# A recommendation tower on one core: Gram steps placed apart, one more table by one-hot products, the last chunk turned on the chip

**Trace summary.** The page is one execution under the profiler, slowest core; times in us unless marked ns, Lnnn a source line. Parts: engine busy times, 40 slices in busy tenths (PEclk is TensorE's granted clock), DMA queues, the critical chain, the costliest instruction groups (busy, mean ns, idle before and its releaser), DMA issues.

```text
span 388.5 us, 14097 instructions
## 1 busy us (share of the span) xinstructions
PE 325.2 (84%) x6128; PEld 300.9 (77%) x6128; DVE 223.5 (58%) x655; ACT 188.1 (48%) x282; POOL 263.9 (68%) x283
## 2 busy tenths in 40 slices
PE   0875888877989898989899798979899798987756
PEld 0765786767989797978799698968799697977745
DVE  1999869645854694557467385547466574503011
ACT  2346563714655464536445464535455463546122
POOL 5777677777777777777777777777777777760020
PEclk9999899955999999999999899998999998999699
DMA  7998633554345443653264434543265435420130
GB/s 177 241 243 247 199 86 76 128 140 105 92 108 128 122 109 72 146 138 82 79 146 136 96 88 104 136 115 84 80 142 141 102 79 113 122 58 3 33 84 0
DMA packets 44639, 44.48 MB, mean 114 GB/s; under 512 B 28738, under 2 KB 34326, under 8 KB 44577
## 3 DMA queue, kind: packets, MB, share of 16 engines
q1 hardware_dynamic: 34350, 25.23, 26.8%
q0 software_dynamic: 8832, 18.00, 18.3%
q10 hardware_dynamic: 1394, 0.35, 0.4%
HBM read 38.01 MB, written 5.55 MB: 112 GB/s over the span
## 4 chain that ended last, share of the span: by engine, by line
PE 70%; DVE 10%; issue 9%; DMA 7%; ACT 3%; SPq 1%; ACTq 0%; DVEq 0%
PE et_ps L528 30%; PE g_ps L547 14%; PE m_ps L504 12%; PE et_ps L520 7%; DVE one_hot L444 7%; PE m_ps L571 5%; DMA et<-tbl_in 4%; PE m_ps L580 1%; DMA gram_rows<-gram 1%; DMA idb<-ids_one_hot 1%; DVE table_lo L433 1%; ACT et L367 1%; DMA zt_raw<-gram_rows 1%; DVE w_lo L429 1%; DVE w_hi L427 1%
## 5 line engine op out<-in xcount | busy, mean ns | idle before, releaser
L325 POOL DMA_INDIRECT rows<-tbl_in,idx x272 | 260.8, 959 | 86.4 <-issue 77.2
L444 DVE TENSOR_SCALAR one_hot<-idb,first_row 125x256 fp32r<-125x256 int32 x576 | 181.5, 385 | 73.5 <-PE et_ps L528 39.5
L528 PE MATMUL et_ps<-one_hot,table_hi 125*128 125x256 f32 x576 | 156.5, 306 | 21.5 <-DVE one_hot L444 17.6
L528 PE MATMUL et_ps<-one_hot,table_lo 125*128 125x256 f32 x576 | 148.3, 291 | 0.0
L528 PEld LDWEIGHTS et_ps<-one_hot,table_hi 125*128 125x128 f32 x576 | 115.1, 200 | 27.2 <-issue 15.9
L528 PEld LDWEIGHTS et_ps<-one_hot,table_lo 125*128 125x128 f32 x576 | 115.4, 200 | 0.1
L367 ACT COPY et<-et_ps 128x384 f32<-128x384 f32 (+1 forms) x80 | 86.5, 1085 | 41.7 <-PE et_ps L520 39.9
L547 PE MATMUL g_ps<-et 128*27 128x26 f32 x4096 | 58.6, 196 | 29.7 <-issue 22.1
L547 PEld LDWEIGHTS g_ps<-et 128*27 128x27 f32 x4096 | 47.9, 107 | 41.3 <-issue 34.5
L359 ACT COPY et<-et_ps 128x256 f32<-128x256 f32 (+1 forms) x80 | 44.3, 675 | 39.4 <-PE et_ps L528 39.4
L380 ACT COPY gram<-g_ps 128x416 f32<-128x416 f32 x32 | 28.5, 889 | 66.6 <-PE g_ps L547 66.6
(11 more groups left out here) (44 smaller groups left out, 215.8 us busy)
## 6 DMA issues: line engine op xcount, KB each, us to landing
idb<-ids_one_hot SPq DMA_DIRECT2D x32, 256.0 KB
gram_rows<-gram SPq DMA_DIRECT2D x30, 169.0 KB
rows<-tbl_in,idx POOLq DMA_INDIRECT x272
et<-tbl_in SPq DMA_DIRECT2D x6, 448.0 KB
xt<-dense_t SPq DMA_DIRECT2D x8, 128.0 KB
idb<-ids_one_hot SPq DMA_DIRECT2D x8, 128.0 KB
raw<-tbl_in SPq DMA_DIRECT2D x2, 448.0 KB
zt_raw<-gram_rows SPq DMA_DIRECT2D x15, 48.0 KB
```

Source lines behind the costliest of these rows:

```text
L325: nc.gpsimd.indirect_dma_start(out=rows[:, i % ROW_RING, n, :], out_offset=None, in_=tables[GATHERED[k]], in_offset=bass.IndirectOffsetOnA ...
L444: nc.vector.tensor_scalar(one_hot[0:KP, at % OH_RING, :], idb[0:KP, pair % ID_RING, n % 2, :], first_row[0:KP, 0:1], float(k), ALU.subtrac ...
L528: last = nc.tensor.matmul(ps[:, n % 2 * CH:(n % 2 + 1) * CH], part[0:KP, n, k, :], one_hot[0:KP, at % OH_RING, :], start=k == 0 and part i ...
```

**Old kernel.**

| what | before |
|---|---|
| median of 3 runs | 390.92 us (387.18 to 391.35) |
| profiled execution | 390.34 us, span 388.5 us, mean granted clock 0.952 |
| PE / DVE / ACT / POOL busy | 325.2 / 223.5 / 188.1 / 263.9 us |
| PE's waits: Gram matmuls, for issue alone | 22.1 us, 18 times, longest 2.2 |
| PE's waits: one-hot matmuls, for VectorE's one-hots | 17.6 us, 7 times, longest 10.7 |
| POOL's waits: gathers, for PE's transposes | 7.3 us, 18 times, longest 2.1 |
| DVE busy from 10 to 40 us | 10.0 us in each 10 us |
| second layer (M) starts | at 209.15 and, three phases later, at 340.27 us |

**Reference program.**

```python
e = jnp.stack([tbl_f[ids[:, f]] for f in 0..25], axis=1)        # 2048 x 26 x 128, float32
sd = jnp.einsum('bfd,bd->bf', e, dense)                         # dense: 2048 x 128
ss = jnp.einsum('bfd,bgd->bfg', e, e)
z = concatenate([dense, sd, ss[:, iu, ju]], axis=1)             # pairs above the diagonal
h = concatenate([z, dense], axis=1)                             # 607 columns
h = maximum(h @ W_top1 + b_top1, 0)                             # 512
h = maximum(h @ W_top2 + b_top2, 0)                             # 256
y = h @ W_top3                                                  # 1
```

**Patch.** Table 17 joins the one-hot tables (ten, with OH_RING 12 for 14 and five staging buffers for six); the sixteen gathered tables take four slots of four. The plans are written anew, with other steps between the Gram steps, and with five one-hot steps of the next chunk for four. The dense split follows K0 and has a semaphore of its own; the weights are loaded after the ninth table and split at the first Gram steps. The last chunk's z does not go through DRAM: TensorE turns the Gram columns (A), ScalarE and VectorE copy them into order, TensorE turns them back (V).

```diff
-ONE_HOT = (1, 3, 4, 5, 6, 10, 12, 14, 16)
+ONE_HOT = (1, 3, 4, 5, 6, 10, 12, 14, 16, 17)
...
 PHASE = (
-    "O4 Z0 Z1 G4 G5 G6 G7 X0 Z2 W0 T0 O5 K0 T1 D0 D1 O6 K1 D2 D3 T2 D4 D5 O7 K2 T3 D6 D7 D8 O8 T4 M0 G0 "
-    "G1 G2 G3 T5 O0 T6 Y0 O1 T7 O2 T8 O3 T9").split()
+    "O5 Z0 Z1 G4 X0 G5 T0 O6 G6 Z2 K0 O7 G7 W0 T1 K1 O8 D0 D1 D2 T2 D3 D4 D5 O9 T3 D6 D7 D8 K2 G0 O0 G1 "
+    "M0 G2 T4 Y0 G3 O1 T5 O2 O3 T6 O4 T7").split()
 LAST = (
-    "O4 Z0 Z1 G4 G5 G6 G7 X0 Z2 W0 T0 O5 K0 T1 D0 D1 O6 K1 D2 D3 T2 D4 D5 O7 K2 T3 D6 D7 D8 O8 T4 M0 G0 "
-    "G1 G2 G3 T5 Y0 T6 z0 z1 x0 k0 z2 T7 k1 k2 T8 T9").split()
+    "O5 Z0 Z1 G4 X0 G5 T0 O6 G6 Z2 K0 O7 G7 W0 T1 K1 O8 D0 D1 D2 T2 D3 D4 D5 O9 T3 D6 D7 D8 K2 G0 T4 G1 "
+    "M0 G2 T5 Y0 G3 z0 z1 x0 k0 z2 k1 k2 T6 T7 m0").split()
 TAIL = (
-    "G4 G5 G6 G7 W0 M0 Y0 D0 D1 D2 D3 D4 D5 D6 D7 D8 x0 z0 k0 z1 k1 z2 k2 m0 y0").split()
-AHEAD = 4
+    "G4 Y0 G5 G6 x0 G7 A0 A1 A2 A3 V0 A4 A5 z0 V1 A6 z1 k0 V2 z2 k1 k2 m0 y0").split()
+AHEAD = 5
...
-SIZES = (4, 4, 3, 3, 3)
+SIZES = (4, 4, 4, 4)
...
-OH_RING = 14
+OH_RING = 12
 ROW_RING = 6
-STAGES = 6
+STAGES = 5
...
-            sp.wait_ge(table_lo_done, 5)
+            sp.wait_ge(table_lo_done, 9)
             sp.dma_start(w1_raw[0], w1_dense[0:D, :]).then_inc(w_in[0], 16)
...
-                wait(dve, h1_sums, 2 * c)
+                wait(dve, x_used, c)
...
-                    if c == 1 and n < KZ + 2:
-                        split_weights(n)
+                if kind == "G" and c == 0 and n < 4:
+                    for k in ((0, 1), (2,), (3,), (4,))[n]:
+                        split_weights(k)
...
+                if kind == "A":
+
+                    pe.wait_ge(g_copied, NCH * G_BANKS)
+                    if n >= ET_BANKS:
+                        await_turned(pe, n - ET_BANKS)
+                    for k, i in enumerate(LAST_GROUPS[n][0]):
+                        last = nc.tensor.transpose(et_ps[n % ET_BANKS][0:GROUPS, k * 128:(k + 1) * 128],
+                                                   gram[:, i * GROUPS:(i + 1) * GROUPS], ident[:, :])
+                    last.then_inc(a_done, 1)
+                if kind == "V":
+                    await_turned(pe, LAST_OF_PART[n])
+                    if n == KZ - 1:
+                        pe.wait_ge(ones_turned, 1)
+                    for q in range(QUARTERS):
+                        last = nc.tensor.transpose(last_z(n)[:, q * GROUPS:(q + 1) * GROUPS],
+                                                   turned[:, q, n * 128:(n + 1) * 128], ident[0:GROUPS, 0:GROUPS])
+                    last.then_inc(v_done, 1)
```

More of the change, by code:

```diff
@@ L31 @@
 PHASE = (
-    "O4 Z0 Z1 G4 G5 G6 G7 X0 Z2 W0 T0 O5 K0 T1 D0 D1 O6 K1 D2 D3 T2 D4 D5 O7 K2 T3 D6 D7 D8 O8 T4 M0 G0 "
-    "G1 G2 G3 T5 O0 T6 Y0 O1 T7 O2 T8 O3 T9").split()
+    "O5 Z0 Z1 G4 X0 G5 T0 O6 G6 Z2 K0 O7 G7 W0 T1 K1 O8 D0 D1 D2 T2 D3 D4 D5 O9 T3 D6 D7 D8 K2 G0 O0 G1 "
+    "M0 G2 T4 Y0 G3 O1 T5 O2 O3 T6 O4 T7").split()
 LAST = (
-    "O4 Z0 Z1 G4 G5 G6 G7 X0 Z2 W0 T0 O5 K0 T1 D0 D1 O6 K1 D2 D3 T2 D4 D5 O7 K2 T3 D6 D7 D8 O8 T4 M0 G0 "
-    "G1 G2 G3 T5 Y0 T6 z0 z1 x0 k0 z2 T7 k1 k2 T8 T9").split()
+    "O5 Z0 Z1 G4 X0 G5 T0 O6 G6 Z2 K0 O7 G7 W0 T1 K1 O8 D0 D1 D2 T2 D3 D4 D5 O9 T3 D6 D7 D8 K2 G0 T4 G1 "
+    "M0 G2 T5 Y0 G3 z0 z1 x0 k0 z2 k1 k2 T6 T7 m0").split()
 TAIL = (
-    "G4 G5 G6 G7 W0 M0 Y0 D0 D1 D2 D3 D4 D5 D6 D7 D8 x0 z0 k0 z1 k1 z2 k2 m0 y0").split()
-AHEAD = 4
-LAST_WRITES, LAST_READS = ("SSAA", "SPSPSPSPS")
+    "G4 Y0 G5 G6 x0 G7 A0 A1 A2 A3 V0 A4 A5 z0 V1 A6 z1 k0 V2 z2 k1 k2 m0 y0").split()
+AHEAD = 5
 G_STEPS = 8
@@ L49, in later @@
         return -2
-    return -1 if kind in "WDZXKMYzxkmy" or kind == "G" and n >= G_STEPS // 2 else 0
+    return -1 if kind in "WDAVZXKMYzxkmy" or kind == "G" and n >= G_STEPS // 2 else 0
 PLAN = [(step[0].upper(), p + later(step[0], int(step[1:])), int(step[1:])) for p in range(-1, NCH + 1)
@@ L88 @@
 BIAS_ROW = ZW - 1
+BLOCKS_END = ZW - 4
 QUARTERS = 4
@@ L91 @@
 LANDED = [16 * sum(block[2] == part for block in BLOCKS) for part in range(KZ)]
-LATE = [16 * sum(block[2] == part and LAST_READS[n] == "P" for n, block in enumerate(BLOCKS)) for part in range(KZ)]
+LAST_GROUPS = (((6, 7, 8, 9), (0,), "A"), ((14, 15, 16, 17), (1,), "V"), ((10, 11, 12, 13), (2,), "A"),
+               ((0, 1, 22, 23), (3, 4), "V"), ((24, 25, 2, 3), (5, 6), "V"), ((4, 5), (7,), "A"),
+               ((18, 19, 20, 21), (8,), "V"))
+LAST_OF_PART = (1, 4, 6)
 def z_inputs():
@@ L158, in dlrm_tower @@
         spare = et[:, (ET_TILES - 1) * TILE_W:]
-        raw = sb("raw", [128, 2560])
+        raw = sb("raw", [128, 1024])
         W = KT * D
-        staging = [spare[:, i * W:(i + 1) * W] for i in range(3)] + [raw[:, 0:W], raw[:, W:2 * W], gram[:, 0:W]]
+        staging = [spare[:, i * W:(i + 1) * W] for i in range(3)] + [raw[:, 0:W], gram[:, 0:W]]
         table = [staging[n % STAGES].rearrange("p (k d) -> p k d", k=KT) for n in range(NO)]
         flat_h2, flat_z = [t[:, :, :].rearrange("p a b -> p (a b)") for t in (h2, zt_raw)]
-        w1_raw = [flat_h2, flat_z[:, 0:H1], raw[:, 0:H1], raw[:, H1:2 * H1]]
-        w1_again = raw[:, 2 * H1:3 * H1]
-        w2_raw = raw[:, 3 * H1:5 * H1]
+        w1_raw = [flat_h2, flat_z[:, 0:H1], raw[:, 0:H1], spare[:, W:W + H1]]
+        w1_again = raw[:, H1:2 * H1]
+        w2_raw = spare[:, 0:W]
         w1_parts = [sb(f"w1_{part}", [128, 1 + KZ, H1], f32r) for part in ("hi", "lo")]
@@ L190, in dlrm_tower @@
         z_in = [sem(f"z_in{n}") for n in range(KZ)]
-        z_in_late = [sem(f"z_in_late{n}") for n in range(KZ)]
+        a_done = sem("a_done")
+        a_copied_act = sem("a_copied_act")
+        a_copied_dve = sem("a_copied_dve")
+        ones_turned = sem("ones_turned")
+        v_done = sem("v_done")
         written = sem("written")
@@ L205, in dlrm_tower @@
         x_split = sem("x_split")
+        x_used = sem("x_used")
         h1_sums = sem("h1_sums")
@@ L227, in et_fields, with write_gram @@
             return et_tile(tile).rearrange("d (b f) -> d f b", f=FW)[:, f:f + n, :]
[L229 to L237, removed]
+        def write_gram(eng, c):
+            eng.wait_ge(g_copied, (c + 1) * G_BANKS)
+            for part in range(KZ):
+                wait(eng, z_in[part], c * LANDED[part])
+            for q in range(QUARTERS):
@@ L238, in write_gram, with read_block @@
                 src = gram[32 * q + 1:32 * q + FW, :].rearrange("j (i g) -> j i g", i=F)
                 eng.dma_start(gram_rows[:, :, q, :], src).then_inc(written, 16)
-        def read_block(eng, c, n, name, landed=z_in):
+        def read_block(eng, c, n):
             i0, width, part, at = BLOCKS[n]
[L243 to L250, removed]
+            eng.wait_ge(written, (c + 1) * 16 * QUARTERS)
+            wait(eng, zt_split, c * KZ)
+            if part == KZ - 1:
+                eng.wait_ge(one_set, 1)
+            src = gram_rows[i0:F, i0:i0 + width].rearrange("j i q g -> j i (q g)")
+            eng.dma_start(zt_raw[at:at + width * (F - i0), part, :], src).then_inc(z_in[part], 16)
@@ new lines, in dlrm_tower, with last_z, a_copies, await_turned @@
+        turned = et_tile(TILES * NCH - 3)[0:GROUPS, 0:QUARTERS * ZW].rearrange("g (q r) -> g q r", q=QUARTERS)
+        def last_z(part):
+            return (g_ps + et_ps[ET_BANKS - 1:])[part][:, 0:CH]
+        def a_copies(name, n):
+            return sum(who == name for _, _, who in LAST_GROUPS[:n + 1])
+        def await_turned(eng, n):
+            wait(eng, a_copied_act, a_copies("A", n))
+            wait(eng, a_copied_dve, a_copies("V", n))
+        def copy_group(copy, n, done):
+            columns, blocks, _ = LAST_GROUPS[n]
+            for block in blocks:
+                i0, width, part, at = BLOCKS[block]
+                src = et_ps[n % ET_BANKS][0:GROUPS, columns.index(i0) * 128:(columns.index(i0) + width) * 128]\
+                    .rearrange("g (i q j) -> g q j i", i=width, q=QUARTERS)[:, :, i0 + 1:FW, :]
+                rows_at = part * 128 + at
+                last = copy(turned[:, :, rows_at:rows_at + width * (F - i0)]
+                            .rearrange("g q (j i) -> g q j i", i=width), src)
+            last.then_inc(done, 1)
@@ L300, in _ @@
                         load_ids(pair)
-                        if pair % PAIRS == 0 and pair // PAIRS >= 2:
-                            load_dense(pair // PAIRS)
+                if kind == "O" and n == 6 and 1 <= c < NCH - 1:
+                    load_dense(c + 1)
                 if kind == "W":
-                    write_gram(sp, c, "S")
+                    write_gram(sp, c)
                 if kind == "D":
-                    read_block(sp, c, n, "S")
+                    read_block(sp, c, n)
         @block.gpsimd
@@ L328, in _ @@
                         .then_inc(rows_in[i % ROW_RING], 16)
-            write_gram(pool, NCH - 1, "P")
-            for n in range(len(BLOCKS)):
-                read_block(pool, NCH - 1, n, "P", z_in_late)
         @block.scalar
@@ L342, in _ @@
```

(36 more changed lines are left out.)

**Effect.** New time over old: 0.968, so faster.

| what | before | changed |
|---|---|---|
| median of 4 runs | 391.13 us (387.18 to 396.21) | 377.50 us (375.83 to 378.51) |
| ratio | | 0.968, 95% interval 0.9596 to 0.9764 |
| profiled execution | 390.34 us, span 388.5 us | 375.83 us, span 374.0 us |
| mean granted clock | 0.952 | 0.991 |
| end of the second phase (its last row transposes) | 103.31 us | 106.36 us |

The lower half of the table is read from the ends of the row transposes on the chain of waits. Of the 14.5 us between the two spans, the five inner phases gave 10.6 and the end 7.0, and the start took 3.05 back. In the later comparisons the kernel before spread from 389 to 402 us, wider than the changed one (375.8 to 380.7 us over eight runs), so kernels are compared by their ratios to the kernel before measured beside them, and a ratio leaves out every run that is over 1.5% above the fastest of its kernel.

A forecast was written before the change was run, and what follows sets the result against it. The prediction took TensorE to set the pace, GpSimd close behind: 391 us, less 19 over seven phases, plus 6 at the start, less 6.5 at the end, about 371, taken as 370 us; range 360 to 382, 8 times in 10.

The forecast's parts named there:

- That TensorE sets the pace, with GpSimd close behind: In a phase of the kernel before, TensorE was taken to need 43.7 us and GpSimd's 34 gathers 42.2 us.
- The phase term, -19 us: Over seven phases, Gram steps standing alone and two fewer gathers a chunk were to save 19 us in all.
- The forecast of the phase after, 41 us: A phase of the changed kernel: TensorE about 41 us and still first, GpSimd 39.8 us with 32 gathers.
- 1.7 us of new work: In each phase, one more table by one-hot products costs TensorE 1.89 us; two fewer row transposes return about 0.2.
- 4.5 us of losses removed: In each phase, issue stalls in Gram bursts and slowed work around them, estimated at 4 to 5 us, mostly given back.
- The start, +6 us: Before the phases: a tenth table to prepare, weights loaded later and split in the first Gram steps, 5 to 7 us more.
- The end, -6.5 us: After the last Gram copies: no DRAM write and read back, transposes and copies instead, 6 to 7 us less.
- The strongest way to slower: Stalls recur wherever Gram steps stand, so added products and start are paid in full: 402 us; slower by over 1%: 0.06.

**Why the prediction was right in its direction and range, and too high in its gain.**

It forecast 370 us with a range of 360 to 382; measured were 377.5. The mechanism held, and the sum was off in two of its three terms.

**The main cause.** The kernel is 3.2% faster because two things were taken off the path. The first is the bursts of Gram steps, together with two of the 34 gathers of a chunk. In the kernel before, TensorE set the pace at 42.55 us a phase, with stalls for issue of up to 2 us in a burst and, behind two of eight such stalls, 3.4 us at 1.2 GHz. With the steps apart the issue on the chain of the five inner phases fell from 8.9% (18.9 us) to 0.5% (1.0 us) and the phase to 40.44 us. With the bursts put back into the inner phases of the changed kernel it took 1.0136 of the kernel before where the changed one, measured beside it, took 0.9662: 18 to 20 us. The second is the last chunk's way through DRAM: with it put back the kernel took 385.30 us, 7.9 us more.

**That TensorE sets the pace, with GpSimd close behind: right.** Gram steps apart in the kernel before, with 34 gathers a chunk, left the phase at 42.7 us, now with 17.3 us of TensorE's waits for gathered rows; 34 x 1.24 us are 42.2. With 32 gathers and the bursts the phase was 45.8 us and more. Only with 32 gathers and the steps apart does it fall to 40.4 to 40.6 us. For the phase, then, neither step works without the other.

**The phase term, -19 us: mis-sized; measured -10.6.** The forecast was 43.7 us less 2.7, seven times. The 43.7 was read from two starts of the second layer three phases apart, in the stretch where phases were longest; from the end of the second phase to the end of the seventh the mean is 42.55. And only five phases may be counted here: the first two of the eight lie in what is called the start below, and the last, which has a plan of its own, in the end; what they gain is in those terms. The forecast of the phase after, 41 us, was good: 40.44. It was added up from 1.7 us of new work and 4.5 us of losses removed; with 42.55 us as the phase before, the losses removed come to 42.55 + 1.7 - 40.44 = 3.8 us.

**The start, +6 us: mis-sized; measured +3.05, as the sum of two large terms.** With the Gram steps apart and nine tables the second phase ended at 94.61 us, 8.7 earlier than the 103.31 of before. The forecast had no such term. In the kernel before, the chain stands there on late ids (73.91 to 78.65 us); TensorE is idle for 3.2 us and then works at 1.2 GHz for 17 us, through a burst:

```profile
78.40:95.40 17.00, 12.53 (x290) 11.42 (x291) 8.41 (x26) 5.01 (x8) 12.84 (x14) 0.50 0.46 119
```

With the steps apart no ids are on the chain there and the low clock lasts 3.4 us. But that kernel also loads and splits the dense part at other places, so how much of the 8.7 us is the bursts' is not shown. With the tenth table, slots of four and weights loaded late the second phase ended at 107.05 us (DRAM tail) or 106.36 (as changed); 11.0 of these 12 us are there at the end of the first phase already (70.26 against 59.25 us). In the changed kernel's chain the first ids of chunk 1 stand behind the weights on SyncE's queue, and the weights are split between the one-hots:

```profile
43.98 6.39 DMA idb<-ids_one_hot
...
53.92 0.69 DVE w_lo L461
```

Which of these makes most of the 12 us was not tried. That two terms, one left out and one put at half its size, came out at +3.05 together, not far from the +6 of the forecast, is luck.

**So the swap of table 17, with all that came with it, shows no gain on top of the steps apart.** Steps apart with nine tables took 385.69 us (0.9742 of the kernel before, 0.9695 to 0.9788), steps apart with ten tables and the same DRAM tail 385.30 us (0.9756, 0.9656 to 0.9857). In the traces it saves 10.5 us in the inner phases (213.5 to 203.0) and 2.2 behind them and pays 12.4 at the start. The prediction counted the swap's gain and half of its price, and so not that they would cancel.

**The end, -6.5 us: right;** -7.0 from the end of the seventh phase on, and 7.9 with the way of z through DRAM put back alone, of which 1.9 were 30 matmuls at the low clock (5.72 us for 3.78).

**The strongest way to slower, stalls that come back once per so many instructions wherever Gram steps stand: did not happen.** Stalls of 1 us and more in the inner phases are seen only with runs of four, which cost 18 to 20 us. With runs of two there was none, and the phase was 42.2 us for 40.4 to 40.6. Something does come once per so many instructions, the packets of TensorE's instructions described in the last section: 31 in the five phases of the kernel before and 31 in those of the changed one. Only in the bursts is such a packet followed by a stall.

**What to carry to other kernels.**

Long runs of very small matmuls can cost TensorE more than their own time: look for "issue" in the middle of them, for packets of the instruction queue just ahead of it and for a granted clock under 1 behind it, and put longer matmuls between. Before work is moved from one engine to another, price what the move adds to the filling of the kernel; here the start paid 12.4 us for the 10.5 us that one more table on TensorE gave in all inner phases. When steps are moved in a plan that all engines walk, check what the DMA-issuing engine now queues ahead of the next loads: twice that undid the whole gain here.

**What was not expected of the hardware.**

Isolated runs of 64 tiny matmuls took about 0.7 us, pairs of such runs up to 3.0 us, and four in a row 6.3 us with the stall. The profile's instruction queue moved 0.79 MB in 48 packets, about 16.5 KB each, in the kernel before:

```profile
q8 instruction: 48, 0.79, 0.9%
```

The trace ties the stalls to them. Each of the eight stalls of over 1 us in the five inner phases of the kernel before ends 2.3 to 2.6 us after a packet of this queue has started: the packets of 173.03, 215.64 and 302.65 us, for instance, and the stalls that end at 175.29, 218.04 and 305.00. With the bursts put back, and a one-hot step ahead of the second layer, it is eight of eight again, 2.3 to 2.7 us. The changed kernel takes as many packets in its five phases, 31, and has no such stall. The Trainium skill's page "Runtime: NRT & Kernel Launch", section "Instruction fetch mechanics", says that an engine's instruction memory is refilled in blocks of 16 KiB, 256 instructions, and that the cost of going from one block to the next is mostly hidden. The packet size agrees, and so does the changed kernel; by an estimate from that figure a burst (256 matmuls and as many weight loads) is two such blocks, and in it the fetch is not hidden. That TensorE waits for its next instructions in a stall is read from this timing; no run changed the fetch itself.

Behind the way through DRAM at the end, put back into the changed kernel, 30 matmuls took 5.72 us, without it 3.78. The transfers alone do not do that: in the kernel before, where TensorE worked on other layers meanwhile and stood for 2.7 us at the longest, the same 30 took 3.87 us at a granted clock of 1.00. Where it stood for 11.3 us, the granted clock was 0.50 for 4.2 us of the 30 matmuls, and they took 1.9 us more.
